# q and k taken from PSUM as float32 by ScalarE and split by GpSimd, with fewer and larger transfers

## The edit

ScalarE now copies each quarter from the bank to SBUF as float32 with its bias (`qk_rows`, two buffers), at the place where it wrote the high part. GpSimd makes the high part from the copy (`qk_high`) and subtracts it for the low part (`qk_low`), a step or more later; VectorE's operation is gone. TensorE waits for ScalarE's copy, no longer for the low part, before it writes the bank again. The scratch in DRAM has another order of its axes, a half has 4 stores and 8 loads, and a group's maxima come in 2 transfers in place of 4, for which the order of the heads in `mx` changes. The additions of the bias to the residual on GpSimd (`X_BIAS`) move to other steps. The first batch keeps the split by ScalarE and VectorE (`first_high`, `first_low`).

```diff
--- before.py
+++ after.py
...
     UN = 5
-    LOADS = 12 * 16
-    MROWS = 4 * 16
+    LOADS = 8 * 16
+    MROWS = 2 * 16
     KR = 48
...
-    qk_d = scratch("qk_d", (2, 2, 4, P, T), F16)
+    qk_d = scratch("qk_d", (2, 2, 4, 2 * HD, 4, T), F16)
...
         xl = sb_a("xl", [P, 2, T], F32R)
+        qkf = sb_a("qkf", [P, 2, T], F32)
         qkh = sb_a("qkh", [P, 4, T], F16)
         qkl = sb_a("qkl", [P, 4, T], F16)
         q_op = sb_a("q_op", [P, 2, H // 2, T], F16)
         k_op = sb_a("k_op", [P, 2, H // 2, T], F16)
         m_row = sb_a("m_row", [NT * GH, 2, P], F16)
         v_op = sb_a("v_op", [P, 2, NT, H, 32], F32)
-        mx = sb_a("mx", [P, 2, GH, NT], F32)
+        mx = sb_a("mx", [P, 2, 2, 2, NT], F32)
         prob = sb_a("prob", [P, 2, UN, 2, 512], F32)
...
         XN_T, XN_HIGH, XN_LOW = ((0, 1), (0, 2)), ((0, 1), (0, 2)), ((0, 1), (0, 3))
-        QK, QK_HIGH = ((0, 4), (1, 4), (2, 4), (3, 1)), ((1, 0), (2, 0), (3, 0), (3, 4))
-        QK_LOW = ((1, 0), (2, 0), (3, 0), (0, 1))
+        QK, QK_ROWS = ((0, 4), (1, 4), (2, 4), (3, 1)), ((1, 0), (2, 0), (3, 0), (3, 4))
+        QK_HIGH, QK_LOW = ((1, 1), (2, 1), (3, 1), (0, 0)), ((1, 2), (2, 2), (3, 3), (0, 1))
         V_PROJ, V_PROJ_B, VALUES = ((1, 2), (2, 1)), ((1, 3), (2, 1)), ((1, 3), (2, 3))
...
         PROJ, PROJ_B = ((3, 3), (1, 1)), ((3, 4), (1, 1))
-        X_BIAS = ((1, 4), (3, 2), (3, 2), (3, 2))
+        X_BIAS = ((1, 4), (2, 0), (2, 3), (2, 4))
         X1, X1_STATS, X1_VARIANCE = ((3, 4), (1, 1)), ((0, 0), (1, 2)), ((0, 4), (2, 4))
...
                 for part, rows in enumerate((qkh, qkl)):
-                    sp.dma_start(qk_d[par, part, 2 * j:2 * j + 2].rearrange("i p t -> p i t"),
-                                 rows[:, 2 * j:2 * j + 2, :]).then_inc(qk_stored[j], 16)
-
-            def load_qk(n, par, j, third, a):
-
-                if third == a == 0:
-                    sp.wait_ge(qk_stored[j], 32 * n + 32)
+                    for i in (2 * j, 2 * j + 1):
+                        sp.dma_start(qk_d[par, part, i].rearrange("r c t -> c r t"), rows[:, i, :]
+                                     ).then_inc(qk_stored[j], 16)
+
+            def load_qk(n, par, j, two, a):
+
+                if two and a == 0:
+                    sp.wait_ge(qk_stored[j], 64 * n + 64)
                     sp.sem_inc(S["sp_passed"], 1)
                     if some(UN * (4 * (n - 2) + 2 * j + 2)):
                         sp.wait_ge(S["t_in"], UN * (4 * (n - 2) + 2 * j + 2))
                         sp.sem_inc(S["sp_passed"], 1)
-                row = 64 * a + HD * third
-                for op, i, part in ((q_op, 2 * j, third == 2), (k_op, 2 * j + 1, third == 1)):
-                    heads = qk_d[par, int(part), i].rearrange("(c a d) t -> a d c t", a=2, d=HD)
-                    sp.dma_start(op[row:row + HD, par, 4 * j:4 * j + 4, :], heads[a]).then_inc(ops_in[j], 16)
+                row = 64 * a if two else 64 * a + 2 * HD
+                for op, i in ((q_op, 2 * j), (k_op, 2 * j + 1)):
+                    heads = qk_d[par, :, i, HD * a:HD * (a + 1)].rearrange("s d c t -> s d (c t)")
+                    if two:
+                        halves = heads if op is k_op else heads[0:1].broadcast_to([2, HD, 4 * T])
+                    else:
+                        part = int(op is q_op)
+                        halves = heads[part]
+                    here = op[row:row + (2 * HD if two else HD), par, 4 * j:4 * j + 4, :]
+                    sp.dma_start(here.rearrange("d c t -> d (c t)"), halves).then_inc(ops_in[j], 16)

             def load_shift(G, par, g):

                 sp.wait_ge(S["m_done"], G + 1)
                 sp.sem_inc(S["sp_passed"], 1)
-                for h in range(GH):
-                    row = 64 * (h % 2) + KR
-                    sp.dma_start(q_op[row:row + 1, par, 2 * g + h // 2, :], m_row[NT * h:NT * h + NT, g % 2, :]
+                for a in range(2):
+                    row = 64 * a + KR
+                    sp.dma_start(q_op[row:row + 1, par, 2 * g:2 * g + 2, :], m_row[2 * NT * a:2 * NT * (a + 1), g % 2, :]
                                  ).then_inc(S["mrow_in"], 16)
...
                             piece = UN * g + s - (UN * QK_LOAD[j][0] + QK_LOAD[j][1])
-                            if there and 0 <= piece < 6:
-                                load_qk(n, npar, j, piece // 2, piece % 2)
+                            if there and 0 <= piece < 4:
+                                load_qk(n, npar, j, piece < 2, piece % 2)
                         if prev and (g, s) == XRES:
...
+            def qk_high(n, i):
+
+                pool.wait_ge(S["qkf_done"], 4 * n + i + 1)
+                if some(32 * n):
+                    pool.wait_ge(qk_stored[i // 2], 64 * n)
+                nc.gpsimd.tensor_copy(qkh[:, i, :], qkf[:, i % 2, :]).then_inc(S["qkh_done"], 1)
+
+            def qk_low(n, i):
+
+                pool.wait_ge(S["qkh_done"], 4 * (n - 1) + i + 1)
+                nc.gpsimd.tensor_tensor(qkl[:, i, :], qkf[:, i % 2, :], qkh[:, i, :], ALU.subtract
+                                        ).then_inc(S["qkl_done"], 1)
+
             def residual_rstd(bp, j):
...
                             select(G - 2, s + 2 * UN - LAG, g % 2)
+                        for i in range(4):
+                            for at, half in ((QK_HIGH[i], qk_high), (QK_LOW[i], qk_low)):
+                                if (g, s) == at and at < QK[i] and cur and prev:
+                                    half(b, i)
+                                elif (g, s) == at and at >= QK[i] and nxt:
+                                    half(b + 1, i)
                         if prev:
...
-            def qk_high(n, i, src=ps_q):
+            def qk_rows(n, i, src=ps_q):

                 act.wait_ge(S["qk_in"], 4 * n + i + 1)
-                if some(32 * n):
-                    act.wait_ge(qk_stored[i // 2], 32 * n)
-                nc.scalar.activation(qkh[:, i, :], src[:], ACT.Identity,
-                                     bias=bcol[:, i:i + 1]).then_inc(S["qkh_done"], 1)
+                if 4 * n + i > 5:
+                    act.wait_ge(S["qkl_done"], 4 * n + i - 1)
+                nc.scalar.activation(qkf[:, i % 2, :], src[:], ACT.Identity,
+                                     bias=bcol[:, i:i + 1]).then_inc(S["qkf_done"], 1)
+
+            def first_high(i):
+
+                act.wait_ge(S["qk_in"], i + 1)
+                nc.scalar.activation(qkh[:, i, :], QK_BANK[i][:], ACT.Identity,
+                                     bias=bcol[:, i:i + 1]).then_inc(S["qkf_done"], 1)
...
-            def qk_low(n, i, src=ps_q):
-                dve.wait_ge(S["qkh_done"], 4 * n + i + 1)
-                nc.vector.scalar_tensor_tensor(out=qkl[:, i, :], in0=src[:], scalar=bcol[:, i:i + 1],
+            def first_low(i):
+                dve.wait_ge(S["qkf_done"], i + 1)
+                nc.vector.scalar_tensor_tensor(out=qkl[:, i, :], in0=QK_BANK[i][:], scalar=bcol[:, i:i + 1],
                                                in1=qkh[:, i, :], op0=ALU.add,
...
                 if u < 2:
-                    last = nc.vector.tensor_reduce(dst[:, 2 * u:2 * u + 2, 3], pair_s[:], AX_X, ALU.max)
+                    last = nc.vector.tensor_reduce(dst[:, :, u, 3], pair_s[:], AX_X, ALU.max)
                 elif u < 4:
-                    c = 2 * (u - 2)
-                    nc.vector.tensor_reduce(dst[:, c:c + 2, 2], pair_s[:, :, 0:384], AX_X, ALU.max)
-                    last = nc.vector.tensor_reduce(dst[:, c:c + 2, 0], pair_s[:, :, 384:512], AX_X, ALU.max)
+                    c = u - 2
+                    nc.vector.tensor_reduce(dst[:, :, c, 2], pair_s[:, :, 0:384], AX_X, ALU.max)
+                    last = nc.vector.tensor_reduce(dst[:, :, c, 0], pair_s[:, :, 384:512], AX_X, ALU.max)
                 else:
-                    last = nc.vector.tensor_reduce(dst[:, :, 1].rearrange("p (c a) -> p a c", a=2),
+                    last = nc.vector.tensor_reduce(dst[:, :, :, 1],
                                                    pair_s[:].rearrange("p a (c n) -> p a c n", c=2), AX_X, ALU.max)
...
                     for s in range(UN):
-                        for i in range(4):
-                            if cur and prev and (g, s) == QK_LOW[i] and QK_LOW[i] < QK[i]:
-                                qk_low(b, i)
                         if cur:
                             row_max(G, g, s)
                         if nxt:
                             for c in range(2):
                                 if (g, s) == XN_LOW[c]:
                                     xn_low(b + 1, c)
-                            for i in range(4):
-                                if (g, s) == QK_LOW[i] and QK_LOW[i] >= QK[i]:
-                                    qk_low(b + 1, i)
                             for j in range(2):
...
                     else:
-                        pe.wait_ge(S["qkl_done"], 4 * n)
```

(25 more changed lines are left out.)

## The computation

```python
x: (16, 512, 256) float32                       # 16 batches of 512 tokens
qkv = layernorm(x) @ W_attn + b_attn            # (16, 512, 768), 16 heads of 16 columns
q, k = rope(q), rope(k)
att = softmax(causal(q @ k.T / 4))              # (16, 16, 512, 512)
x = x + (att @ v) @ W_proj + b_proj
xf = layernorm(x)                               # then: top-2 of 8 experts by softmax(xn @ gate_w.T)
x = x + swiglu(xf, shared) + sum_e w[:, e] * swiglu(xf, expert_e)
```

## Where the time went without the edit

| | |
|---|---|
| time, three runs | 1953.97 us median (1950.47 to 1954.92) |
| profiled execution | 1952.97 us, span 1951.3 us |
| TensorE busy over the span | 1627.0 us (83%) |
| VectorE busy | 1166.6 us (60%) |
| ScalarE busy | 855.7 us (44%) |
| GpSimd busy | 779.6 us (40%) |
| chain of waits that ended last | TensorE 65%, VectorE 14%, issue 6%, ScalarE 3%, DMA 1%, GpSimd 1% |

### One profiled run, no edit

The page is one execution under the profiler, slowest core; times in us unless marked ns, Lnnn a source line. Parts: engine busy times, 40 slices in busy tenths (PEclk is TensorE's granted clock), DMA queues, the critical chain, the costliest instruction groups (busy, mean ns, idle before and its releaser), DMA issues.

```text
span 1951.3 us, 45086 instructions
## 1 busy us (share of the span) xinstructions
PE 1627.0 (83%) x15313; PEld 1125.0 (58%) x15315; DVE 1166.6 (60%) x2062; ACT 855.7 (44%) x1273; POOL 779.6 (40%) x1005
## 2 busy tenths in 40 slices
PE   3689999999999998669931299397999999999996
PEld 2345545555555453347520166155899999999985
DVE  5678888888888888534830177175444444444432
ACT  1356666666666666423300022154444444444442
POOL 1123333333333333330067400602566666666662
PEclk9799999999999999679975599699999999999999
DMA  2323333333333332144520152022333333333331
GB/s 67 106 78 93 107 112 107 104 102 104 103 111 99 99 95 91 37 155 137 178 58 4 36 189 88 25 73 79 55 65 63 62 62 64 63 65 65 64 62 23
DMA packets 162563, 163.34 MB, mean 84 GB/s; under 512 B 23537, under 2 KB 153073, under 8 KB 162418
## 3 DMA queue, kind: packets, MB, share of 16 engines
q1 hardware_dynamic: 132210, 125.65, 20.6%
q0 software_dynamic: 30208, 35.81, 11.3%
HBM read 100.82 MB, written 60.30 MB: 83 GB/s over the span
## 4 chain that ended last, share of the span: by engine, by line
PE 65%; DVE 14%; another core or an unknown queue 9%; issue 6%; ACT 3%; DMA 1%; POOL 1%; SPq 0%; DVEq 0%; ACTq 0%; POOLq 0%
PE bank L1615 21%; PE pair_s L1979 9%; PE pair_s L1615 6%; PE bank L1979 5%; PE pair_t L1979 5%; PE bank L1748 4%; PE pair_s L1675 4%; DVE mx L1165 2%; PE pair_t L1722 2%; PE bank L1764 2%; DVE mx L1168 2%; PE pair_t L1968 2%; ACT qkh L861 2%; DVE qkl L1077 1%
## 5 line engine op out<-in xcount | busy, mean ns | idle before, releaser
L884 ACT ACTIVATE prob<-pair_t 128x1024 f32<-128x1024 f32 x320 | 327.8, 1024 | 245.2 <-PE pair_t L1722 240.4
L702 POOL TENSOR_SCALAR_AFFINE_SELECT prob<-prob 128x256 f32<-128x256 f32 (+1 forms) x448 | 198.4, 457 | 468.5 <-ACT prob L884 467.1
L818 POOL DMA_INDIRECT out_x<-ysb,tok_rows x136 | 218.3, 1605 | 203.2 <-ACT ysb L1025 152.9
L1979 PE MATMUL pair_s<-xt,wbuf 128*128 128x256 f16 (+1 forms) x1728 | 195.8, 269 | 4.2 <-DVE xt L1564 4.0
L1615 PE MATMUL pair_s<-wsh,xt 128*128 128x512 f16 x768 | 185.1, 391 | 13.0 <-issue 10.2
L1615 PE MATMUL bank<-wbuf,early 128*128 x1632 | 190.2, 273 | 1.0 <-ACT ysb L1025 0.8
L780 POOL DMA_INDIRECT tok_d<-tok_w,dest_i x128 | 123.5, 965 | 159.3 <-DVE dest_i L1424 120.6
L799 POOL DMA_INDIRECT xrow<-xhl_d,tok_rows x136 | 137.5, 1011 | 120.3 <-DMA tok_rows<-tok_d 79.2
L1748 PE MATMUL bank<-prob,v_op 128*32 128x512 f32 (+3 forms) x2048 | 180.8, 449 | 2.1 <-POOL prob L702 1.9
L1573 DVE SCALAR_TENSOR_TENSOR early<-pair_s,h_s,sg 128x512 f32<-128x512 f32 (+1 forms) x72 | 51.9, 721 | 218.2 <-PE pair_s L1979 196.6
L1979 PEld LDWEIGHTS pair_s<-xt,wbuf 128*128 x1728 | 164.1, 98 | 25.3 <-issue 4.8
(11 more groups left out here) (259 smaller groups left out, 3082.8 us busy)
## 6 DMA issues: line engine op xcount, KB each, us to landing
q_op<-qk_d SPq DMA_DIRECT2D x192, 64.0 KB, 2.4
k_op<-qk_d SPq DMA_DIRECT2D x192, 64.0 KB, 2.4
x_in<-in_L_attn_x SPq DMA_DIRECT2D x16, 512.0 KB, 4.2
qk_d<-qkh SPq DMA_DIRECT2D x32, 256.0 KB, 2.3
qk_d<-qkl SPq DMA_DIRECT2D x32, 256.0 KB, 2.7
xres<-in_L_attn_x SPq DMA_DIRECT2D x16, 512.0 KB, 4.5
x_d<-x SPq DMA_DIRECT2D x32, 256.0 KB, 2.1
xhl_d<-xhl SPq DMA_DIRECT2D x32, 256.0 KB, 2.5
```

The costliest lines, as they stand in the source:

```text
L702: last = nc.gpsimd.affine_select(out=v, in_=v, compare_op=ALU.is_ge, fill=0.0, base=0, pattern=[[0, v.shape[1]], [1, P]], channel_multipli ...
L818: pool.indirect_dma_start(out=out, out_offset=bass.IndirectOffsetOnAxis(ap=tok_rows[:, k, 0:1], axis=0), in_=ysb[:, k % ROWS_AHEAD], in_of ...
L884: nc.scalar.activation(prob[:, half, u].rearrange("p a n -> p (a n)"), pair_t[:].rearrange("p a n -> p (a n)"), ACT.Exp, scale=exp_by).the ...
L1979: last = nc.tensor.matmul(out[:, w * k:w * k + w], wbuf[:, a], xt2[:, par, x, 0:w], start=(i == 0), stop=(i == 3 * CC - 1))
```

## Measured

The edit cost 23.0% of the run time.

| | before | changed |
|---|---|---|
| time, median | 1954.53 us (1950.47 to 1960.10, 10 runs) | 2403.53 us (2397.92 to 2410.33, 9 runs) |
| ratio to before | | 1.2301, 95% interval 1.2279 to 1.2322 |
| span of the profiled execution | 1951.3 us | 2402.5 us |
| TensorE busy | 1627.0 us | 1695.0 us |
| DMA packets | 162563 | 139778 |

A forecast was written before the change was run, and what follows sets the result against it. The prediction took steady attention as bound by TensorE's work plus the waits VectorE leaves in it. A gain of 1.8 us a batch over 15 batches, 27 us, gave 1927 us, 1902 to 1953 us in 8 of 10 cases.

The forecast's parts named there:

- the chain goes between TensorE and VectorE: In steady attention, waits alternate between these engines, busy 186.6 and 176.3 of 200 us; a batch's period is TensorE's work plus VectorE-caused waits.
- a freed bank: In attention, TensorE gets the bank one step sooner: 1.8 us a batch taken of 2.0 lost to low parts, 27 us total.
- GpSimd's estimate of 2.05 us a quarter: GpSimd's new high/low split in attention: 1.4 + 0.65 us a quarter, 8 us a batch, held by 28 us idle.
- The rival that was named: GpSimd's 1.4 us operations delay selects; TensorE waits 0.7 us four times a batch beyond its gain: about 1966 us; slower 0.10.
- The fewer transfers change little: Attention's DMA transfers: fewer of them change little, since no TensorE wait for them is among the long ones; no size given.

## Looking back

### Why the prediction was wrong

The forecast was 1927 us (1902 to 1953), and the time is 2403.5 us. The main cause is the transfers: q and k went through DMA access patterns whose outermost size is 2 for half of the loads and 4 for the stores, and they ran on 2 and 4 of the 16 DMA engines, by their busy shares of 0.13 and 0.27. With the old transfers put back and all else of the change kept, the kernel took 1928.8 us; with the new transfers alone put into the kernel before it took 2360.7 us, in one run, against 1954.7 us.

1. That the chain goes between TensorE and VectorE and that a freed bank is worth about 1.8 us a batch, 27 us in all: the run with the old transfers agrees with it. That kernel was 25.9 us faster than the kernel before, TensorE's busy time rose from 186.6 to 192.3 us of 200, and its waits for the low parts, 23.4 us in 600 us, left the list. It still has the shift rows in 2 transfers and the bias additions at their new steps, so the 25.9 us belong to all of these, and how much is the freed bank's alone was not timed.
2. GpSimd's estimate of 2.05 us a quarter: it measured 0.61 + 1.16 = 1.77 us, at 108.8 us of 200 busy, and the selects held TensorE little longer: its weight loads waited 18.2 us for them in 600 us with the old transfers, against 12.8 us before. The rival that was named, a GpSimd that delays the selects, was the wrong one. (Its 1966 us comes out with a gain of 2.0 us a batch; with the 1.8 us of the forecast it is 1969 us.)
3. "The fewer transfers change little": this is the step that failed. It was argued from the fact that TensorE had no long waits for transfers in the kernel before. That told of the old access patterns, and the new ones were counted by number and size and not read for their outermost dimension. Four loads of 128 KB a half, in the patterns `[2, 16, 2048]`, kept 0.13 of the DMA engines busy and moved 51 GB/s, at which their 512 KB alone would take 10.3 us; the stores kept 0.27 busy and moved 92 GB/s, where the kernel before reached 350 GB/s.
4. How the slow transfers reached TensorE: not by q and k coming late, but by the shift rows, the row maxima that SyncE moves into the operand of the shifted scores. SyncE issues in a fixed order, and it stood 5.7 us in place of 2.4 us for the stores to land before it could issue the loads and then the shift rows, which had been ready for 7.6 us in the half that was followed. Issued behind the loads of two blocks, 4 KB of shift rows landed after 10.40 us; with those loads by 16 rows, in the same form and place, after 1.74 us. In the kernel's text the shift rows' own outermost size is 2, so it fits that they share the busy engines with the loads. A 512 KB load of x, issued after them, landed after 10.4 us, against 4.0 us with the loads by 16 rows, so a large transfer was held up too; which engines a transfer took isn't in the trace.
5. Sizes: loads by 16 rows in the changed kernel took 230.1 us off (2173.4 us). The new stores, in the kernel with loads by 16 rows as before, put 168.4 us on (2097.2 us), and from there the loads of the change make the other 306.3 us. The cost also depends on what stands beside it: the new transfers cost 406 us in the kernel before and 475 us (2403.5 less 1928.8) behind GpSimd's split. The 69 us fit the low parts' coming later from GpSimd. In the changed kernel SyncE waited 2.7 us a half for them ahead of the stores, and with the new transfers alone it had no such wait; TensorE's stand at the shift rows was 13.4 us each time against 11.1 us, and 2.3 us over 30 halves is 69 us. No run changed that wait alone, so this is not shown. With the old transfers SyncE waited as long for the low parts, and the kernel was faster all the same.

The Trainium skill's page "DMA: Bandwidth & Descriptors", section "Queues, rings and completion order", says that each DMA engine consumes the descriptors of a queue in ring order; the 10.40 and 1.74 us of the same small transfer agree with that.

### What to carry to other kernels

Before fewer and larger transfers are counted as a gain, read the outermost size of both sides of each new access pattern: a leading copy or head index of 2 or 4 in front of the rows cut the rate to 51 or 92 GB/s here, at 128 KB a transfer. Small transfers that another engine awaits should not stand behind transfers on few engines, nor behind a wait for a store, in one queue's order. And when a change holds two parts that can be built apart, forecast and time them apart: here one was worth 26 us, and the other cost 475 us on top of it.

### What the runs showed of the hardware beyond that

In the changed kernel TensorE's granted clock went from 1.00 to 0.50, the level of 1.2 GHz, while TensorE stood idle for the shift rows, and over 400 to 600 us it was 0.81, against 1.00 before. The same number of TensorE instructions, 15313, was busy for 1695.0 us and not 1627.0. The output projection shows it, in 400 to 470 us of the changed kernel; in the kernel before, one of its products took 397 ns:

```profile
L1810 PE MATMUL bank<-wp,y_t 128*128 128x256 f32 x16 | 6.0, 521 | 0.1
```

In the half that was followed it stands right behind the wait for the shift rows, and so meets the lower level. And SyncE's issue isn't free: with the old transfers, and 12 loads in place of 8 ahead of the shift rows, the kernel took 1982.6 us and not 1928.8. Four more issues of about 0.46 us in each of 30 halves are 55 us, and the loss is 53.8 us, so they cost about as much as if all of it were on the path.
